# Tail weights normed and split inside the slot iterations, the tail worked by token tiles, and the output product in fp16 halves

### What does this kernel compute?

```python
x = x + slots3(_layernorm(x), ctx)          # the slot iterations
x = x + attn(_layernorm(x))                 # the tail: attention
x = x + ffn(_layernorm(x))                  # the tail: experts

# slots3
Pn = rmsnorm(P, input_norm_w); k_proj = Pn @ Wk.T; v_proj = Pn @ Wv.T
for _ in range(3):
    q = rmsnorm(slots, slot_norm_w) @ Wq.T
    a = softmax(q @ k_proj.T * d ** -0.5, axis=-2)        # over the slots
    a = a / (a.sum(-1, keepdims=True) + EPS)
    slots = gru_cell(a @ v_proj, slots, gru_wi, gru_wh, gru_bi, gru_bh)

# attn
q, k, v = split(x @ w_qkv.T)                # 16 heads of 32
q, k = rmsnorm(rope(q)) * q_norm_w, rmsnorm(rope(k)) * k_norm_w
out = softmax(causal(q @ k.T / sqrt(32))) @ v @ w_out.T

# ffn
weights = top2_softmax(hamming(tanh(x @ proj_w.T / 0.3)))  # 6 experts of 256
out = sum_e weights[e] * (gelu(x @ w1[e]) @ w2[e])
```

### What was edited?

1. Iterations 2 and 3 are unrolled instead of a loop. In iteration 2, 40 units of 128x512 fp32 (qkv, w1, w2 and output weights) are loaded one by one beside the context tiles and squared on ScalarE; GpSimd adds the sums, and one small matmul gives the four norms. In iteration 3 they are loaded again and split: ScalarE makes the high half, VectorE the low half, written over context tiles that this iteration has already used.
2. In the third iteration the splits and squares of the new slots, which only a fourth would read, are left out, and the small tables of the tail are computed ahead of the gates. The load of x also moves ahead.
3. Both layer norms of the tail go by token tile: add, norm, transpose into the tile's own PSUM bank, high half, low half, and for the first the projection. In the q/k preparation GpSimd takes over an add from VectorE, and ScalarE one of each two copies of the transposed heads.
4. In the attention no weights are split any more; the copy of the turned maxima goes from ScalarE to VectorE. The attention's output is kept in groups of four heads, split into halves, transposed by DMA, and multiplied by the split output weights in three fp16 passes; groups 0 and 1 are multiplied before the last head's values, groups 2 and 3 behind.
5. In the feed-forward the router's product goes first, then three hidden products; four GELU buffers instead of two let hidden products run up to four ahead.

```diff
--- before.py
+++ after.py
...
+        tail_w = region(0, TAIL_UNITS * GU).bitcast(F16).rearrange("p (u a e) -> p u a e", u=TAIL_UNITS, a=2)
+        hwh = region(0, 12 * K).bitcast(F16).rearrange("p (a q t) -> p a q t", a=2, q=12)
+        att_t = region(0, 4 * GU).bitcast(F16).rearrange("p (g i a t) -> p g i a t", g=HG, i=TT, a=2)
+        att16 = region(4 * GU, 4 * GU).bitcast(F16).rearrange("p (g i a d) -> p g i a d", g=HG, i=TT, a=2)
+        att32 = [region((8 + n) * GU, GU).rearrange("p (i d) -> p i d", i=TT) for n in range(2)]
...
+        PASSES = ((0, 3, 0), (3, 6, 1), (6, 9, 2), (9, 10, 3))
+
+        def tail_src(k, g, j):
+            if k == 2:
+                return w2[bass.ds((g - 6) * (C * P) + j * P, P), :]
+            w, first = ((wqkv_t, 0), (w1_t, 3), (None, 6), (wout_t, 9))[k]
+            return w[j * P:(j + 1) * P, bass.ds((g - first) * D, D)] if k < 3 else w[j * P:(j + 1) * P, :]
+
...
+        H_BANK = [(ps[4], ps[5], ps[1], ps[2])[q] if q < 4 else ps[4 + q % 2] for q in range(12)]
+        O_BANK = (ps[4], ps[5], ps[6], ps[3])
+        T_BANK = (ps[4:8], (ps[0], ps[1], ps[2], ps[7]))
...
+            load_units(1, 0, QK_UNITS)
+            sp.wait_ge(part_low, NT)
+            for first, last, k in PASSES:
+                def load_square(g, j):
+                    load_pt(1, g, j)
+                    sp.wait_ge(cx_sq, NT + g * RING + j - (RING - 1))
+                    sp.dma_start(cx[:, j, :], tail_src(k, g, j)).then_inc(cx_in[j], 16)
+
+                tiles(sp, load_square, first, last)
+            tiles(sp, lambda g, j: load_pt(1, g, j), PASSES[-1][1])
+            load_units(1, QK_UNITS, UNITS)
+
+            load_units(2, 0, QK_UNITS)
+            sp.wait_ge(cx_sq, NT + TAIL_UNITS)
+            tiles(sp, lambda g, j: load_pt(2, g, j), 0, 1)
+            for first, last, k in PASSES:
+                def load_split(g, j):
+                    load_pt(2, g, j)
...
+
+            for g in range(HG):
+                sp.wait_ge(att_low, g + 1)
+                sp.dma_start_transpose(att_t[:, g].rearrange("p i a t -> p (i a) t"),
+                                       att16[:, g].rearrange("p i a d -> p (i a d)")).then_inc(att_in[g], 16)
             for i in range(TT):
...
+                if it == 1:
+                    for first_g, last_g, k in PASSES:
+                        def add_square(g, j):
+                            n = NT + g * RING + j
+                            pool.wait_ge(cx_sq, n + 1)
+                            pool.wait_ge(cx_ms, n)
+                            pool.tensor_tensor(aw[:, 80 + k:81 + k], aw[:, 80 + k:81 + k], aw[:, 84 + j:85 + j], ALU.add)\
+                                .then_inc(cx_ms, 1)
+
...
+            def head_add(n):
+                pool.wait_ge(qk_raw, n + 1)
+                rot = rope_t[:, n % 2]
+                pool.tensor_tensor(rot, rot, rope_t[:, SWAP[n % 2]], ALU.add).then_inc(qk_rot, 1)
...
+                def square_unit(g, j):
+                    n = NT + g * RING + j
+                    act.wait_ge(cx_in[j], 16 * (NG + g + 1))
+                    act.wait_ge(cx_ms, n - (RING - 1))
+                    act.activation(junk[:, :], cx[:, j, :], ACT.Square, accum_out=aw[:, 84 + j:85 + j]).then_inc(cx_sq, 1)
+
+                def unit_half(g, j):
+                    n = (g - 1) * RING + j
+                    act.wait_ge(cx_in[j], 16 * (NG + TAIL_UNITS // RING + g))
+                    act.wait_ge(updated, (ITERS - 1) * NT + n + 1)
+                    act.activation(pn_tile(n, 0), cx[:, j, :], ACT.Copy, scale=aw[:, 92 + k:93 + k]).then_inc(part_high, 1)
+
                 def square(g, j):
...
+                    tiles(act, plain, 0, 1)
+                    act.wait_ge(pool_pow, 4)
+                    for first_g, last_g, k in PASSES:
+                        def with_half(g, j):
+                            unit_half(g, j)
+                            plain(g, j)
+
+                        tiles(act, with_half, first_g + 1, last_g + 1)
+                    tiles(act, plain, PASSES[-1][1] + 1)
                 for c in range(C):
...
-            def high_x(n, c):
-                act.wait_ge(xn_turned, C * n + c + 1)
-                split_high(xh[n][:, 0, c], ps[c][:, :], S_X, xh_high)
-
-            act.wait_ge(slots_high, C * (ITERS + 1))
-            act.wait_ge(slots_low, C * (ITERS + 1))
-            act.wait_ge(unit_used, ITERS * UNITS)
...
-            def keep_m(h):
-                act.wait_ge(m_turned, h + 1)
-                act.activation(qa_rows(h, slice(96, P)), S_BANK[2][96:P, :].bitcast(F16)[:, K:2 * K], ACT.Copy).then_inc(m_kept, 1)
...
+            def att_halves(g):
+                act.wait_ge(att_set, 4 * (g + 1))
+                act.activation(att16[:, g, :, 0], att32[g % 2], ACT.Copy).then_inc(att_high, 1)
+
...
+            def keep_xn(i):
+                act.wait_ge(xh_low, TT + i + 1)
+                act.activation(xnT[:, :, i * P:(i + 1) * P], T_BANK[1][i].rearrange("p (c t) -> p c t", c=C), ACT.Copy).then_inc(x32_set, 1)
+
...
                 else:
-                    tiles(dve, plain)
+                    def unit_low(g, j):
+                        n = (g - 1) * RING + j
+                        dve.wait_ge(part_high, NT + n + 1)
+                        split_low(pn_tile(n, 1), cx[:, j], aw[:, 92 + k:93 + k], pn_tile(n, 0), part_low)
+
...
+                    if it == 1:
+                        tiles(dve, plain, 0, NG - 1)
+                        dve.wait_ge(norm_sum, 3)
+                        dve.tensor_scalar(aw[:, 88:92], ps[6][:, 0:4], S_W ** -2, TINY, ALU.mult, ALU.add).then_inc(norm_in, 1)
...
                     dve.wait_ge(gate_step, GATE_STEPS * it + 4 * a + 4)
-                    if a == C - 1:
+                    if a == C - 1 and not final:
                         low_slots(0)
                         low_slots(1)
                     dve.wait_ge(unit_used, unit + 5)
                     dve.scalar_tensor_tensor(ea[:, 2], A[3][:, :], st[:, 29:30], ea[:, 2], ALU.mult, ALU.add).then_inc(n_in_set, 1)
-                    if a == C - 1:
+                    if a == C - 1 and not final:
                         low_slots(2)
                         add_squares(it + 1)
...
-            def low_x(n, c):
-                dve.wait_ge(xh_high, C * n + c + 1)
-                split_low(xh[n][:, 1, c], ps[c][:, :], S_X, xh[n][:, 0, c], xh_low)
-
-            def low_w(w, c):
-                dve.wait_ge(qkvh_high, w * C + c + 1)
...
-                                  cos, ALU.mult).then_inc(vec, 1)
-                if n >= 1:
-                    dve.wait_ge(qk_rot, n)
+                                  cos, ALU.mult)
                 for s in range(2):
-                    dve.tensor_tensor(sw[:, :, s], sh[:, :, 1 - s], sn[:, s].unsqueeze(1).to_broadcast([P, H, HD // 2]),
-                                      ALU.mult).then_inc(vec, 1)
-                count[0] += 3
-                dve.wait_ge(vec, count[0])
-                dve.tensor_tensor(rot, rot, rope_t[:, 2], ALU.add).then_inc(qk_rot, 1)
+                    ins = dve.tensor_tensor(sw[:, :, s], sh[:, :, 1 - s], sn[:, s].unsqueeze(1).to_broadcast([P, H, HD // 2]),
+                                            ALU.mult)
+                ins.then_inc(qk_raw, 1)
             def head_norm(n):
                 dve.wait_ge(rope_sq, n + 1)
...
+            def keep_m(h):
+                dve.wait_ge(m_turned, h + 1)
+                dve.tensor_copy(qa_rows(h, slice(96, P)), S_BANK[2][96:P, :].bitcast(F16)[:, K:2 * K]).then_inc(m_kept, 1)
...
                 dve.wait_ge(pv_mm, 2 * pair + 2)
                 step(dve.reciprocal(r.rearrange("p (h i) -> p h i", h=2), src[:, :, :, HD]))
                 for k in range(2):
-                    h = 2 * pair + k
-                    dve.tensor_tensor(att[:, :, h * HD:(h + 1) * HD], src[:, k, :, 0:HD],
+                    at = (2 * (pair % 2) + k) * HD
+                    dve.tensor_tensor(att32[pair // 2 % 2][:, :, at:at + HD], src[:, k, :, 0:HD],
                                       r[:, 4 * k:4 * k + 4].unsqueeze(2).to_broadcast([P, TT, HD]), ALU.mult).then_inc(att_set, 1)
+
+            def att_rest(g):
+                dve.wait_ge(att_high, g + 1)
+                dve.tensor_tensor(att16[:, g, :, 1], att32[g % 2], att16[:, g, :, 0], ALU.subtract).then_inc(att_low, 1)
...
+                    keep_m(h + 1)
                 low_p(h, 0)
                 if h + 2 < H:
                     for k in range(4):
...
-                    split_low(lo, src, st[:, 92 + u // 12:93 + u // 12], hi, ffn_low)
                 if h >= 3 and h % 2 == 1:
                     normal((h - 3) // 2)
+                if h >= 7 and h % 4 == 3:
+                    att_rest((h - 7) // 4)
             normal(H // 2 - 1)
-            for g in (1, 3):
-                dve.wait_ge(att_turned, g + 1)
-                dve.tensor_copy(att_t[:, g], ps[g][:, :]).then_inc(att_kept, 1)
```

(85 more changed lines are left out.)

427 lines of the change are left out of this document (167 added, 260 removed).

### What did one profiled run look like?

The page is one execution under the profiler, slowest core; times in us unless marked ns, Lnnn a source line. Parts: engine busy times, 40 slices in busy tenths (PEclk is TensorE's granted clock), DMA queues, the critical chain, the costliest instruction groups (busy, mean ns, idle before and its releaser), DMA issues.

```text
span 1592.2 us, 23580 instructions
## 1 busy us (share of the span) xinstructions
PE 1498.1 (94%) x7344; PEld 693.5 (44%) x7344; DVE 895.1 (56%) x1893; ACT 583.0 (37%) x1076; POOL 170.8 (11%) x229
## 2 busy tenths in 40 slices
PE   8999999999999999999999999999999894776799
PEld 4444444444444444444444444444444342444443
DVE  2477877777526555455443555555545528689522
ACT  2745454444212323323322232332332115678221
POOL 0111111111000000000000000000000203567000
PEclk9999999999999999999999999999999997898799
DMA  8266666655341111111123211111112343000000
GB/s 305 89 184 180 191 180 172 153 149 134 107 113 40 53 46 53 53 46 53 53 66 100 66 53 46 53 53 46 53 53 79 107 164 132 0 2 1 1 0 27
DMA packets 136725, 137.46 MB, mean 86 GB/s; under 512 B 82288, under 2 KB 82544, under 8 KB 136688
## 3 DMA queue, kind: packets, MB, share of 16 engines
q1 hardware_dynamic: 134256, 125.44, 27.3%
q0 software_dynamic: 2432, 11.53, 1.9%
HBM read 95.00 MB, written 25.17 MB: 75 GB/s over the span
## 4 chain that ended last, share of the span: by engine, by line
PE 84%; DVE 9%; ACT 3%; issue 2%; POOL 1%; DMA 0%; DVEq 0%; POOLq 0%; SPq 0%; ACTq 0%
PE banks L1334 84%; DVE aw L1205 1%; DVE pn L853 1%; DVE diag L952 1%; DVE ea L1221 1%; PE banks L1337 1%; ACT qu L581 0%; DVE h L1221 0%; ACT h L798 0%; ACT pn L581 0%; DVE ea L982 0%; DVE junk L1211 0%; DMA pn<-in_wk 0%; ACT pn L795 0%; DVE hs L853 0%
## 5 line engine op out<-in xcount | busy, mean ns | idle before, releaser
L1334 PE MATMUL banks<-qu,pt 128*128 128x512 f16 x2304 | 529.4, 379 | 6.1 <-DVE qu L973 3.6
L1334 PE MATMUL banks<-ah,pn 128*128 128x512 f16 x2304 | 529.0, 379 | 2.4 <-DVE ah L1002 2.2
L647 ACT ACTIVATE ea<-banks,st 128x512 f32<-128x512 f32 x192 | 149.2, 777 | 556.0 <-DVE st L992 556.0
L1334 PEld LDWEIGHTS banks<-qu,pt 128*128 128x128 f16 x2304 | 224.6, 98 | 280.6 <-ACT qu L581 9.1
L1334 PEld LDWEIGHTS banks<-ah,pn 128*128 (+1 forms) x2304 | 223.2, 98 | 280.4 <-issue 15.0
L1002 DVE SCALAR_TENSOR_TENSOR ah<-ea,st,ah 128x512 f16<-128x512 f32 x192 | 144.3, 752 | 151.6 <-ACT ah L652 151.6
L990 DVE TENSOR_REDUCE st<-banks 128x1 f32<-128x512 f32 x192 | 132.6, 691 | 109.4 <-PE banks L1334 109.4
L652 ACT ACTIVATE ah<-ea,st 128x512 f16<-128x512 f32 x192 | 138.5, 722 | 81.7 <-DVE st L1000 81.7
L1005 DVE SCALAR_TENSOR_TENSOR acc<-ea,st,acc 128x512 f32<-128x512 f32 x192 | 143.2, 746 | 0.0
L1334 PE MATMUL banks<-pn 128*128 128x512 f16 (+1 forms) x416 | 124.9, 462 | 8.7 <-DMA pn<-in_wk 5.8
L1334 PE MATMUL banks<-hs,wr 128*128 128x512 f16 x576 | 130.3, 382 | 0.3 <-DVE hs L853 0.2
(11 more groups left out here) (244 smaller groups left out, 1161.0 us busy)
## 6 DMA issues: line engine op xcount, KB each, us to landing
pt<-pt_scratch SPq DMA_DIRECT2D x128, 256.0 KB, 2.6
wr<-weight_units SPq DMA_DIRECT2D x84, 256.0 KB, 2.7
cx<-in_ctx SPq DMA_DIRECT2D x64, 256.0 KB, 2.9
pt_scratch<-pt SPq DMA_DIRECT2D x64, 256.0 KB, 2.9
weight_units<-wr SPq DMA_DIRECT2D x28, 256.0 KB, 2.9
pn<-in_wi_t SPq DMA_DIRECT2D x3, 1024.0 KB, 12.2
pn<-in_wh_u SPq DMA_DIRECT2D x4, 768.0 KB, 13.8
pn<-in_wqkv_t POOLq DMA_DIRECT2D x4, 768.0 KB, 4.5
```

What stands on the lines that cost most here:

```text
L647: act.activation(ea[:, j % 2], SC[j % 2][:, :], ACT.Exp, bias=st[:, 80 + j % 2:81 + j % 2], scale=st[:, 25:26], accum_out=st[:, 84 + j % 2 ...
L1334: return pe.matmul(o, w, r, start=start, stop=stop, **kw)
```

### How long did it take before?

| | before |
|---|---|
| time, median of 3 | 1593.52 us |
| the profiled execution's own time | 1593.96 us |
| its span | 1592.2 us |
| PE busy | 1498.1 us (94%) |
| DVE, ACT, POOL busy | 895.1, 583.0, 170.8 us |
| chain that ended last: PE, DVE, ACT | 84%, 9%, 3% |
| DMA | 137.46 MB, mean 86 GB/s |

### What did the forecast say?

TensorE was taken to bound iterations 2 and 3, the order of small steps the time behind the third. Gains of 20 + 4 + 9 + 4 less 2 make 35 us, giving 1558 us, range 1545 to 1574.

### Did it help?

Run time went up by 0.68%.

The changed kernel takes 1605.30 us (median of 4 runs, 1603.87 to 1607.65) against 1593.28 us beside it: 1.0068 of the time before, 95% interval 1.0051 to 1.0085. Its profiled execution took 1606.3 us, with a span of 1604.5.

What follows compares the result with a forecast made beforehand.

Steps and rivals of the forecast that it cites:

- Fourth: Feed-forward: the router runs beside hidden products, 4 us less; the rest is TensorE's and stays.
- The charge of 2 us for the work put into iterations 2 and 3: Iterations 2 and 3: squares, splits and 20 MB of weight loads fit beside TensorE's work, charged 2 us.
- the strongest way to a loss: Inserted split: TensorE waits 0.7 us on each of 80 tiles, 56 us lost, near 1614 us; slower 0.05.
- The start of the tail: First add of slots to attention: projection norms and splits leave the path, attention starts 20 us before its 1399.33.
- The q/k steps: Tail before attention: the eight steps keep their pace, as GpSimd takes over an add and ScalarE drops the squares.
- The attention: Attention: ScalarE gets room, VectorE swaps splits for copies and residuals, GpSimd falls silent; 4 us of 82 less.
- The output product: Behind attention: only the last group of heads stays behind the last head, 8 to 9 us; 9 us less.

### Why the forecast of 35 us less came out as 12 us more

The main cause: behind the attention, in the feed-forward, ScalarE's queue held up the half that TensorE needed next, so that TensorE stood idle for about 2 us in each of nine rounds (17.7 us in the list of waits) and worked at a granted clock of 0.83 to 0.88 around most of these gaps. The stretch took 105.4 us, against 76.8 before. Issuing the hidden product ahead of the expert product, an edit on TensorE alone, brought it to 76.1 us and the kernel to 1577.4 us, 1.1% below the kernel before.

**The step that failed** is "Fourth, the router runs beside hidden products, 4 us less; the rest of the feed-forward is TensorE's and stays." It was read from a stretch in which TensorE had been busy without a break. That was a fact of the old order, and the change replaced the order on three engines. ScalarE serves, in one queue, the GELU four tiles ahead and the high half of the current tile. In the new order the GELU stands first, and it waits for a hidden product that TensorE issues last before it needs that very half. Each round then ends in a series: hidden product, GELU (0.6 to 0.7 us), high half (0.6), low half (0.7), expert product. In one round of the changed kernel's timeline the input of the half had been ready for 5.8 us when the GELU began. The four buffers did not help: the GELU that they allow four tiles ahead is itself what stands in the way. The Trainium skill says in TensorE: Matmul & The Clock Gate, section "Architectural detail: the array is 16× 32×32, not 1× 128×128", that ScalarE's queue is strictly first in, first out; the round in this trace agrees, as the half begins 0.59 us after the GELU does and not when its input is ready.

That the pair of orders is at fault, and nothing else of the change, three runs show: ScalarE's order turned round alone gave 1580.9 us; TensorE's alone 1577.4; and the new feed-forward order put alone into the kernel before made that one 1.4% slower (1619.7 us), with the same nine waits. The 4 us forecast for the router beside hidden products did not come either: with the hidden product issued first the stretch takes 76.1 us against 76.8 before. Its first 68 matmuls, the router's among them, take 16.6 us there, and for about the first ten of these us the granted clock is 0.50, the 1.2 GHz level.

How the 28.6 us divide: with the gaps filled by products with zero weights, the wait unchanged, the granted clock stayed at 1.00, which is the 2.4 GHz level, and the stretch fell from 105.4 to 95.4 us. So 10 us are the clock, and 18 to 19 the idle time; since the same order took 102.1 to 102.2 us in four other profiles, the clock's part may be as low as 7.

**The charge of 2 us for the work put into iterations 2 and 3** was too small, and for a reason that the forecast did not look at. Squares, splits and loads cost next to nothing, 0.2 us at the end of iteration 3 (below); the 0.7 us on each of 80 tiles that the forecast named as the strongest way to a loss did not occur. But one small product, the sum of the weight norms, was asked for by VectorE at the head of a group, when TensorE could only issue it after using all that VectorE had made: a wait of 4.05 us and a slow tile behind it, 5.95 us at the end of iteration 3. With the wait moved by one tile the sums came 5.8 us sooner, 0.2 us behind the kernel before, and the kernel took 1599.6 us. At the feed-forward's first matmul 3.1 of the 5.8 us were left; the rest of the kernel's gain arose inside the feed-forward, which that edit does not touch.

**The start of the tail**, where the norms and splits of the projection weights were to leave the path, was right in mechanism and nearly in size. Attention began 12.3 us sooner where 20 were forecast, and 5.95 of the missing 7.7 came in with the delayed iteration; counted from the sums of iteration 3 it is 18.2 us. With the delay taken out, by the wait moved one tile, attention began 15.9 us sooner. The q/k steps kept their pace as forecast, 4.7 us each.

**The attention** took 78.3 us from the first maxima to the last low half, against 82.3: 4.0 less, as forecast from the work taken off the engines: in that stretch VectorE's busy time fell from 77.9 to 72.1 us, ScalarE's from 69.6 to 54.5, GpSimd's from 56.9 to nothing.

**The output product** was forecast to give 9 us and gave 2.9: 15.1 us from the last low half to the first add instead of 18.0. The forecast held that only the last group of heads stays behind the last head. But the products of groups 0 and 1 wait for the same VectorE step as the last head's values and were issued ahead of them, so that they lay in the path: 54 matmuls in 8.16 us, at a granted clock of 0.74 in that stretch. With the values first it took 11.9 us, TensorE busy without a break; with groups 0 and 1 of three token tiles made early as well, 8.1 us, at a granted clock of 1.00. In that order the path is 9.9 us shorter than before the change: the gain was there, and the place of the products in TensorE's order gave two thirds of it away.

**The second layer norm**, by token tiles, took 13.5 us from the first add to the feed-forward's first matmul, against 10.4. The forecast gave it no term. Why it is longer was only read from the chain (on VectorE the adds, statistics, norms and low halves of four tiles follow one another) and not tried.

The terms add up: 5.95 - 18.2 - 4.0 - 2.9 + 3.0 + 28.6 is 12.4 us, as measured at the last adds. With five edits together (hidden products ahead of expert products, the wait for the norms one tile later, two groups of the output product early, a fill by GpSimd moved away from VectorE's products, and the first hidden product ahead of the router's) the kernel takes 1558.2 us. That this is the time forecast is chance: it holds a gain of some 7.5 us from GpSimd's fill, a wait that both kernels have and the forecast did not know of, while the 4 us for the router are not in it.

### What carries over to other kernels?

Before a stretch is booked as "bound by TensorE and unchanged", follow one round of the new order through each in-order queue: an operation that looks ahead and still waits for its input must not stand before one that is due now, or the depth of the buffers is worth nothing. Ask of every wait inserted into a pipeline whether the other side can answer before it has used up all that it was given; here the same wait one tile later left none on the other side. And a product meant to fill a gap must be releasable before the gap, or it lies in the path that it was meant to shorten.

### What did the runs show of the hardware that was not expected?

- A fill by GpSimd of 32x8192 fp16, 6.92 us, held up VectorE for as long. The four diagonal products beside it took 6.79 us, in the second iteration 0.88, and 0.88 with the fill moved away; there the fill drew out another step, of 128x32 fp32, to 6.98 us, from 0.24 in the kernel before. The Trainium skill, SBUF — State Buffer, section "🔬 SBUF: two separate sides", describes a port pair that the two engines share as a lock which one of them holds for a whole instruction; these rows agree. At the end of the third iteration it cost TensorE a wait of 6.8 us in the kernel before and of 6.0 in the changed one.
- With gaps of 2 us between pieces of 5.4 to 8.2 us of work the granted clock stood at 0.83 to 0.88 in six of the eight windows of the feed-forward's rounds, and with the gaps filled by products with zero weights at 1.00. A fill of the second layer norm sped up the 68 matmuls behind it by 3.4 us and made the norm 0.8 us longer.
- The same feed-forward order took 105.4 and 105.6 us in two profiles (the changed kernel, and the one with GpSimd's add earlier) and 102.1 to 102.2 us in four others. So a mend elsewhere can seem to win 3 us that arise in a later stretch that it does not touch; the kernel's time alone does not show it, a marker ahead of that stretch does.
